# Second attention with values stationary in column bands and denominators summed on GpSimd

### Which function is being tuned?

```python
q = (tgt @ Wq.T).reshape(b, t, H, HD).transpose(0, 2, 1, 3)   # H = 16, HD = 16
k = (src @ Wk.T).reshape(b, s, H, HD).transpose(0, 2, 1, 3)   # s = 77
v = (src @ Wv.T).reshape(b, s, H, HD).transpose(0, 2, 1, 3)
scores = jnp.einsum('bhtd,bhsd->bhts', q, k) / np.sqrt(HD)
scores = jnp.where(attention_mask[:, None, None, :], scores, -jnp.inf)
attn = jax.nn.softmax(scores, axis=-1)
out = jnp.einsum('bhts,bhsd->bhtd', attn, v)
out = out.transpose(0, 2, 1, 3).reshape(b, t, d)
return out @ Wo.T
```

### What was edited?

The values of a pair of heads become the stationary side, 32 columns wide, in four bands of output partitions, and the turned probabilities move past them, so the output comes already turned. The ones columns go; GpSimd adds up each head's 77 exponentials in a tree of seven additions (VectorE does it for the last tile). VectorE takes the reciprocals, ScalarE spreads them over 16 columns for each head, TensorE turns them, and VectorE multiplies them into the output between the two halves of the soft-max of a later tile. The mask is put into the scores by four one-row bfloat16 products instead of ScalarE's copies.

```diff
+BLOCKS = [(0, 0), (1, 1), (2, 2), (3, 3), (1, 0), (2, 1), (3, 2), (4, 3)]
+BW = 2 * HD
...
+def key_chunk(c):
+
+    return min(HALF * (c // 5) + P * (c % 5), HK - P)
+
+
+def value_pieces():
+
+    for h in range(H):
+        half, first = h // 8, NK * (h % 8)
+        for n, (c, pair) in enumerate(BLOCKS):
+            if pair == h % 8 // 2:
+                a, z = max(first, P * c), min(first + NK, P * c + P, HALF)
+                if a < z:
+                    yield h, 8 * half + n, HALF * half + a - key_chunk(5 * half + c), a - first, z - a
...
+        tree = cut(masks, 1600, [H, 32]); wide = cut(masks, 2112, [H, HD])
...
-        va = cut(late, B * 2 * HALF, [B, KC, 3, HD + 1])
-        lw = B * 2 * HALF + B * KC * 3 * (HD + 1)
+        va = cut(late, B * 2 * HALF, [B, 2 * len(BLOCKS), BW])
...
+            for h, block_n, row, token, n in value_pieces():
+                sp.dma_start(va[row:row + n, :, block_n, HD * (h % 2):HD * (h % 2) + HD],
+                             vtok[token:token + n, :, HD * h:HD * h + HD]).then_inc(q["ld_va"], 16)
...
-            for n in range(7, len(NORMS)):
-                reciprocal_roots(n)
+
+            def denominators(t):
+
+                s3 = sc[t % 2].rearrange("p (h t) -> p h t", h=H)
+                after(pool, q["a_den"], t)
+                pool.wait_ge(q["a_exp"], t + 1)
+                seq(nc.gpsimd.tensor_tensor(tree, s3[:, :, 0:32], s3[:, :, 32:64], ALU.add))
+                seq(nc.gpsimd.tensor_tensor(tree[:, :, 0:13], tree[:, :, 0:13], s3[:, :, 64:NK], ALU.add))
+                for n in (16, 8, 4, 2):
+                    seq(nc.gpsimd.tensor_tensor(tree[:, :, 0:n], tree[:, :, 0:n], tree[:, :, n:2 * n], ALU.add))
+                after(pool, q["a_rden"], t)
+                nc.gpsimd.tensor_tensor(den[:], tree[:, :, 0], tree[:, :, 1], ALU.add).then_inc(q["a_den"], 1)
+
+            for t in range(T - 1):
+                denominators(t)
+                if t in (4, 8, 13):
+                    reciprocal_roots({4: 7, 8: 8, 13: 9}[t])
+            reciprocal_roots(10)
...
-                        w = min(P, HK - P * c)
+                        a, w = (P * c, min(P, HK - P * c)) if pre == "n" else (key_chunk(c), P)
                         last = tr(ps[0:w, first + (k + j) % 2, P * (c - c0):P * (c - c0) + P],
-                                  sc[k % 2][:, P * c:P * c + w])
+                                  sc[k % 2][:, a:a + w])
...
-            for r in range(4):
-                last = mm(ps[:, r, 0:4 * NK], ones_bf[0:1, :], spread(mrow[0], 1, [1, 4, NK]))
-            last.then_inc(q["a_mask"], 1)
...
-                    pe.wait_ge(q["a_att"], n - 2)
+                    pe.wait_ge(q["a_wide"], n - 2)
                     for m in range(KD):
-                        last = tr(ps[:, 7, D + P * m:D + P * m + P], att[:, P * m:P * m + P])
+                        last = tr(ps[:, 7, D + P * m:D + P * m + P],
+                                  wide[:, 8 * m:8 * m + 8, :].rearrange("p h e -> p (h e)"))
                 last.then_inc(q["a_tx"], 1)
...
+                    pe.wait_ge(q["a_att"], n - 2)
                     for m in range(KD):
                         last = mm(ps[:, 7, D:2 * D], xa[:, KD + m, :], wo1s[:, m, :], m == 0, m == KD - 1)
...
-            def scores1(i, k, seeded=True):
+            def scores1(i, k):
                 t = 2 * i + k
                 p = k % 2
                 pe.wait_ge(q["a_q"], t + 1)
+                for r in range(4):
+                    if r % 2 == 0:
+                        after(pe, q["a_sub"], 4 * t - 2 + r)
+                    mm(ps[:, r, 0:4 * NK], ones_bf[32 * r:32 * r + 1, :],
+                       spread(seed[32 * r:32 * r + 1, p, :], 1, [1, 4, NK]))
                 for m in range(2):
                     for r in range(4):
-                        if m == 0 and seeded:
-                            pe.wait_ge(q["a_seed"], 4 * t - 3 + r)
                         rows = slice(32 * r, 32 * r + 32)
                         last = mm(ps[:, r, PW * m:PW * m + PW], qT[p][rows, m, :], kb1[rows, p, m, :],
                                   False, True, skip_group_check=True)
...
                 after(pe, q["a_att"], t)
-                for c in range(KC):
-                    if c % 4 == 0:
-                        pe.wait_ge(q["a_pt"], 3 * t + c // 4 + 1)
-                    h0, n = heads_of(c)
-                    last = mm(ps[:, 6, 17 * h0:17 * (h0 + n)], pt[p][:, c, :], va[:, p, c, 0:n, :],
-                              c == 0, True, skip_group_check=True)
+                for half in range(2):
+                    for n, (c, pair) in enumerate(BLOCKS):
+                        if (half, n) in ((0, 0), (0, 4), (1, 0)):
+                            pe.wait_ge(q["a_pt"], 3 * t + 2 * half + n // 4 + 1)
+                        last = mm(ps[BW * pair:BW * pair + BW, 6, P * half:P * half + P],
+                                  va[:, p, 8 * half + n, :], pt[p][:, 5 * half + c, :], n < 4, n >= 4)
                 last.then_inc(q["a_pv"], 1)
...
+            def widen(i, k):
+
+                n = 2 * i + k
+                act.wait_ge(q["a_rden"], n - 2)
+                act.wait_ge(q["a_tx"], n)
+                copy(wide, spread(rden[:], 2, [P, H, HD])).then_inc(q["a_wide"], 1)
...
-            def seeds(i, k, bands):
-
-                t = 2 * i + k
-                for u in bands:
-                    a, z = BANDS[u]
-                    act.wait_ge(q["a_sub"], 4 * t - 3 + u)
-                    copy(ps[:, u, 0:NK * (z - a)].rearrange("p (h t) -> p h t", t=NK),
-                         spread(seed[:, k % 2, :], 1, [P, z - a, NK])).then_inc(q["a_seed"], 1)
-
             def step1(i, k, p1=True, p2=True, nxt=True):
+                if p2:
+                    widen(i, k + 1)
                 if nxt or p2:
                     ev_columns(i, k + 1, nxt, p2)
                 if p1:
                     ev_pt(i, k - 1, "a", (0, 1))
                 if nxt:
-                    seeds(i, k + 1, (0, 1))
                     ev_q(i, k + 1)
-                    seeds(i, k + 1, (2,))
                 if p1:
                     ev_pt(i, k - 1, "a", (2,))
                 if nxt:
-                    seeds(i, k + 1, (3,))
                     exps(i, k, "a", HD ** -0.5)
...
+                        after(dve, q["a_den"], t - 1)
                         v.tensor_tensor(o, src, spread(top, 3, [P, 2, 4, NK]), ALU.subtract).then_inc(q["a_sub"], 2)
+                        if u == 0 and between is not None:
+                            between()
...
+            def recip1(i, k):
+
+                t = 2 * i + k
+                dve.wait_ge(q["a_den"], t + 1)
+                after(dve, q["a_wide"], t)
+                v.reciprocal(rden[:], den[:]).then_inc(q["a_rden"], 1)
+
             def att1(i, k):
 
                 t = 2 * i + k
                 dve.wait_ge(q["a_pv"], t + 1)
-                o = ps[:, 6, 0:H * (HD + 1)].rearrange("p (h e) -> p h e", e=HD + 1)
-                seq(v.reciprocal(rden[:], o[:, :, HD]))
-                dve.wait_ge(q["a_tx"], t + 3)
-                v.tensor_tensor(att.rearrange("p (h e) -> p h e", e=HD), o[:, :, 0:HD],
-                                spread(rden[:], 2, [P, H, HD]), ALU.mult).then_inc(q["a_att"], 1)
+                dve.wait_ge(q["a_xt"], t + 4)
+                v.tensor_tensor(xa[:, KD:2 * KD, :], ps[:, 6, 0:D].rearrange("p (m t) -> p m t", m=KD),
+                                xa[:, KD:2 * KD, :], ALU.mult).then_inc(q["a_att"], 1)
...
-                att1(i, k - 2)
-                soft(i, k, "a")
-                res1(i, k - 2, last)
+                recip1(i, k - 2)
+                soft(i, k, "a", lambda: att1(i, k - 2))
                 if nxt:
                     xn0(i, k + 2, "a")
+                res1(i, k - 2, last)
                 norm_stats(tile_of(i, k - 2))
...
+            s3 = sc[1].rearrange("p (h t) -> p h t", h=H)
+            dve.wait_ge(q["a_exp"], T)
+            dve.wait_ge(q["a_rden"], T - 1)
+            seq(v.tensor_reduce(den[:, 0:8], s3[:, 0:8, :], AX.X, ALU.add))
+            dve.wait_ge(q["a_exp"], T + 1)
+            v.tensor_reduce(den[:, 8:H], s3[:, 8:H, :], AX.X, ALU.add).then_inc(q["a_den"], 1)
+            recip1(TB - 1, 1)
```

More of the change, by code:

```diff
@@ L229, in build @@
         csum = cut(late, B * 2 * PW, [KD, NG])
-        va = cut(late, B * 2 * HALF, [B, KC, 3, HD + 1])
-        lw = B * 2 * HALF + B * KC * 3 * (HD + 1)
+        va = cut(late, B * 2 * HALF, [B, 2 * len(BLOCKS), BW])
+        lw = B * 2 * HALF + B * 2 * len(BLOCKS) * BW
         wq1s = cut(late, lw, [KD, D]); wo1s = cut(late, lw + 512, [KD, D])
@@ L259, in build @@
         yo = [cut(masks, 1600 + 256 * p, [D]) for p in range(4)]
-        seed = cut(masks, 3700, [B, NK])
+        seed = masks[:, 3700:3700 + NK].bitcast(BF16).rearrange("p (b t) -> p b t", b=B)
         wrs = sb("w_router", [KD, 32])
@@ L289, in build @@
```

(59 more changed lines are left out.)

### What does the profiler show before the change?

One profiled execution on the slowest core, in us unless ns is written; L12 is line 12 of the kernel. 1 busy time (PEld: TensorE's weight loads), 2 busy tenths in 40 slices (PEclk: granted clock), 3 DMA queues, 4 the chain that ended last, 5 costly groups with the idle time before them and its releaser, 6 DMA issues.

```text
span 685.2 us, 11758 instructions
## 1 busy us (share of the span) xinstructions
PE 669.4 (98%) x3826; PEld 468.1 (68%) x3827; DVE 397.3 (58%) x988; ACT 314.7 (46%) x629; POOL 138.2 (20%) x118
## 2 busy tenths in 40 slices
PE   8999999999999999999999999999999999999995
PEld 7777677777764443599999845666655877777774
DVE  4788977878833534888887739322344444444421
ACT  3455345335445556576777633111243444444530
POOL 3100000000000000740000000664023233334334
PEclk9999999999999999999999999999999999999998
DMA  9761000000015000000066100332463666667553
GB/s 293 207 228 49 0 1 0 0 0 0 1 62 184 0 1 8 1 2 1 2 240 251 64 30 8 118 118 86 157 175 52 172 178 177 177 176 176 153 115 39
DMA packets 54102, 63.46 MB, mean 93 GB/s; under 512 B 11390, under 2 KB 38096, under 8 KB 54062
## 3 DMA queue, kind: packets, MB, share of 16 engines
q1 hardware_dynamic: 46142, 52.68, 23.4%
q0 software_dynamic: 7920, 10.27, 9.0%
HBM read 46.12 MB, written 16.65 MB: 92 GB/s over the span
## 4 chain that ended last, share of the span: by engine, by line
PE 94%; DVE 2%; ACT 1%; issue 1%; DMA 1%; POOL 0%; POOLq 0%; SPq 0%; DVEq 0%; ACTq 0%
PE ps L587 84%; PE ps L590 11%; DMA early<-in_wk 1%; DVE stats L1827 1%; POOL out_rows L545 0%; ACT work L1353 0%; DVE x_rows L2104 0%; POOLq L137 0%; DVE work L1960 0%; DVE maxes L1958 0%; DVE mean_var L1840 0%; ACT middle L1387 0%; DVE early L1866 0%; DVE masks L1915 0%; ACT work L1430 0%
## 5 line engine op out<-in xcount | busy, mean ns | idle before, releaser
L587 PE MATMUL ps<-middle,work 128*128 128x256 f32 (+5 forms) x856 | 173.4, 411 | 1.1 <-ACT work L1353 0.8
L1353 ACT ACTIVATE work<-ps 128x512 f32<-128x512 f32 (+3 forms) x205 | 80.6, 436 | 147.3 <-PE ps L590 136.4
L587 PEld LDWEIGHTS ps<-middle,work 128*128 128x128 f32 (+1 forms) x856 | 113.1, 163 | 49.1 <-issue 30.2
L587 PE MATMUL ps<-late,work 32*128 32x154 f32 (+4 forms) x848 | 113.2, 356 | 0.6 <-ACT work L1353 0.6
L545 POOL DMA_INDIRECT out_rows<-masks x43 | 67.7, 1574 | 140.3 <-DMA out_rows<-masks 60.9
L587 PE MATMUL ps<-work,late 128*128 128x256 f32 (+1 forms) x416 | 83.0, 352 | 0.0
L587 PEld LDWEIGHTS ps<-late,work 128*128 128x128 f32 (+2 forms) x848 | 78.2, 176 | 6.3 <-issue 2.6
L587 PEld LDWEIGHTS ps<-work,late 128*128 128x128 f32 x416 | 69.4, 190 | 15.3 <-issue 7.0
L590 PE MATMUL ps<-consts_sb,work 128*128 128x128 f32 (+1 forms) x552 | 77.4, 275 | 1.4 <-DVE work L1830 0.7
L587 PE MATMUL ps<-early,late 128*128 128x512 f32 (+2 forms) x192 | 77.8, 608 | 0.3 <-ACT early L1503 0.3
L590 PEld LDWEIGHTS ps<-consts_sb,work 128*128 128x128 f32 (+1 forms) x552 | 63.7, 140 | 17.7 <-issue 9.7
(11 more groups left out here) (245 smaller groups left out, 809.5 us busy)
## 6 DMA issues: line engine op xcount, KB each, us to landing
late<-in_w SPq DMA_DIRECT2D x36, 512.0 KB, 4.4
early<-in_w SPq DMA_DIRECT2D x16, 512.0 KB, 10.6
expert_rows<-work SPq DMA_DIRECT2D x34, 130.0 KB, 2.7
work<-expert_rows SPq DMA_DIRECT2D x34, 130.0 KB, 2.9
middle<-in_w SPq DMA_DIRECT2D x8, 512.0 KB, 8.2
out_rows<-x_rows SPq DMA_DIRECT2D x4, 512.0 KB, 3.0
x_rows<-in_x SPq DMA_DIRECT2D x2, 768.0 KB, 10.6
late<-in_ws SPq DMA_DIRECT2D x3, 512.0 KB, 3.9
```

Source lines behind the costliest of these rows:

```text
L587: return nc.tensor.matmul(o, l, r, start=start, stop=stop, **kw)
L1353: return nc.scalar.activation(o, i, ACT.Copy)
```

### How fast was the old version?

| what | before |
| --- | --- |
| time, median of 3 (lowest to highest) | 687.25 us (687.06 to 691.75) |
| span of the profiled execution | 685.2 us |
| busy over the span: PE, DVE, ACT, POOL | 669.4, 397.3, 314.7, 138.2 us |
| busy in 350 to 360 us, of 10 us: PE, DVE, ACT, POOL | 10.00, 8.58, 7.00, 1.02 us |
| busy in 310 to 320 us, of 10 us: PE, DVE, ACT, POOL | 10.00, 8.89, 7.02, 0.00 us |
| chain that ended last, share of PE | 94% |

### What did the forecast say?

It took TensorE, busy 10.00 of every 10 us in the second attention, as the bound. Shorter steps gave 5 x 0.75 + 8 x 0.4 = 7 us, less 3 for stalls and the last sum: 682.5 us, range 674 to 693.

### Faster or slower?

Change in run time: +0.75%.

The changed kernel takes 692.64 us (median of 8 runs, 690.26 to 699.96) against 687.08 us for the kernel before beside it: a ratio of 1.0075, with a 95% interval from 1.0046 to 1.0104. It is slower by about 5.6 us; the profiled execution spans 688.7 instead of 685.2 us.

A forecast was written before the change was run, and what follows sets the result against it.

The forecast's parts named there:

- The step that failed: GpSimd's sums in the second attention: 4.3 us, with gaps 5.0 a tile, just under a step, with three reciprocal roots queued behind.
- The bands: TensorE's values in the second attention: 32 overlapping passes at about 0.03 us, 1.0 us a tile, 1.25 us saved.
- The mask: One-row mask products on TensorE in the second attention: they add some 0.3 us a tile.
- The steps: Second attention's loop: 5.7 us a step, 6.3 in eight that finish a feed-forward row, against about 6.5 and 6.7.
- GpSimd's tree: GpSimd's seven dependent additions per tile in the second attention: estimated 4.3 us, with gaps 5.0.
- The prediction's slower case: GpSimd's additions take 1 us each, 7 us a tile sets the pace: about 697 us; slower by over 1%, chance 0.19.
- The roots: Three reciprocal roots queued behind GpSimd's sums in the second attention: 2 to 3 us of stalls.
- The end: Last tile of the second attention: its sum on VectorE costs about 1 us.

### Why was the prediction wrong?

The forecast was 682.5 us, a gain of 4 to 5; the time was 692.64, a loss of 5.6. That 692.64 still lies inside the stated range of 674 to 693 us is luck: the wait that made it was in none of the forecast's terms.

**The main cause is one wait at the start of the attention.** GpSimd works in the order of its program, and when the first denominators were due it still had some 7.5 us of feed-forward updates in front of them. VectorE's first reciprocal idled 8.18 us and TensorE 7.73. With the first tile's sum alone put on VectorE the kernel took 685.91 us, 6.7 less than the changed kernel; with the first two sums put ahead of the last update on GpSimd itself it took 686.88, 5.8 less. So it is the place in the queue, not the engine, that cost this.

**The step that failed.** The prediction asked only whether GpSimd's sums fit into a step, and put behind them three reciprocal roots. It left out what GpSimd was doing when the first sum was due, and so put the wait for that sum at nothing; it was 8.18 us. The table of before shows GpSimd idle from 310 to 320 us and nearly so from 350 to 360. The window in which the first steps of the attention lie was another matter (us, then PE, PEld, DVE, ACT, POOL busy with counts, then TensorE's clock):

```profile
290.00:300.00 10.00, 9.91 (x96) 8.91 (x97) 8.87 (x12) 8.74 (x19) 8.03 (x7) 1.00 0.01 2
```

GpSimd was busy for 8.03 of these 10 us, and no engine then waited for it. As the old kernel took its denominators out of TensorE's product, that work was off the critical path; the change put it on.

**The clock, not foreseen.** After its 7.73 us of idling TensorE worked at a granted clock of 0.50 and 0.55 in the next two stretches of 2 us, at or near the lower of its two levels (1.2 of 2.4 GHz). With the idle time filled by products that nobody reads, the clock stayed at 1.00 and that step was 1.3 us shorter, so in that step the wait cost more than its length. The median fell from 692.64 to 690.54 us, but the intervals of the two kernels overlap, and with the clock kept up and the wait left in the kernel is still slower than before (690.54 against 687.33 us, a ratio of at least 1.0036): the clock alone does not make the loss.

**The bands: right in kind, a little dearer.** The prediction gave 1.0 us a tile for 32 passes in four column bands instead of 2.25 us for 20 passes with the probabilities stationary; they took 1.23 us. Eight projection passes that also move 128 columns, but use the whole array, take 1.14 us in the same step, 0.14 us each; so 0.04 us a pass means that bands run beside each other. The Trainium skill says the same under "TensorEngine Tiling (Array Packing)", section "Key Properties": different tiles can load weights and multiply in parallel. The trace agrees.

**The mask: right.** 0.3 us a tile predicted, 0.32 measured.

**The steps: right.** 5.7 us in the loop and 6.3 in the eight steps that finish a feed-forward row were predicted; output products follow each other by 5.6 and 6.18 us, where before it was 6.4 and 6.65 (the prediction had read 6.5 and 6.7, and 10.00 busy us of every 10 for TensorE, which were 9.91 and 9.38 where the attention begins and ends). The first, the thirteenth and the last output product, before and after:

```profile
299.29 1.03 PE L587 MATMUL ps<-late,work 128*128 128x256 f32 x4
...
378.26 1.03 PE L587 MATMUL ps<-late,work 128*128 128x256 f32 x4
...
394.19 1.03 PE L587 MATMUL ps<-late,work 128*128 128x256 f32 x4
```

```profile
306.33 1.03 PE L623 MATMUL ps<-late,work 128*128 128x256 f32 x4
...
379.78 1.08 PE L623 MATMUL ps<-late,work 128*128 128x256 f32 x4
...
396.75 1.10 PE L623 MATMUL ps<-late,work 128*128 128x256 f32 x4 [0.40 <-DVE work L2178]
```

From the first to the thirteenth the kernel before takes 378.26 - 299.29 = 78.97 us and the changed one 379.78 - 306.33 = 73.45: 5.5 us gained. With the 1.0 us lost from there to the last, these steps together gave 4.5 us in the profiled runs, which is the 4 to 5 that were forecast for the whole.

**GpSimd's tree: right in kind, a little too long.** The seven additions take 3.9 us, from 1.30 for 512 elements down to 0.23 for 16, and 4.3 with the gaps; 5.0 was estimated. The prediction's slower case, 1 us for each addition whatever its size, did not come about; the slower outcome came by another way.

**The roots: about the size, by another way.** The prediction had three reciprocal roots stall the sums behind them, for 2 to 3 us. Two of the three steps with a root lasted 6.88 instead of 6.18 us, 1.4 us together, but not because a sum was late: from 285 to 400 us VectorE waited for a sum of GpSimd only twice, 8.18 us at the start and 1.30 at the end. The timeline of the first of the two steps shows what came ahead of the reciprocal instead:

```profile
328.31 0.38 DVE L1872 BATCH_NORM_AGGREGATE mean_var<-stats 128x2 f32<-128x6 f32 x4
328.72 0.17 DVE L1874 TENSOR_SCALAR var_eps<-mean_var 128x4 f32<-128x4 f32 x1
328.80 0.25 DVE L2171 RECIPROCAL rden<-den 128x16 f32<-128x16 f32 x1
...
329.63 0.44 PE L626 MATMUL ps<-consts_sb,masks 128*128 128x128 f32 x2 [0.98 <-ACT masks L1389]
```

VectorE prepares the root's input, 0.38 and 0.17 us, ahead of the reciprocal, so TensorE waits 0.98 us for the widened reciprocals, where the step before had 0.27. That the forecast's stalls and these are of a like size is chance.

**The end.** The prediction put the last tile's sum on VectorE at about 1 us. From the thirteenth output product to the last the changed kernel lost 396.75 - 379.78 - (394.19 - 378.26) = 1.0 us. What made it was not taken apart: VectorE's two sums take 1.6 us there, and the third root stood ahead of the fifteenth sum, for which the reciprocal waited 1.30 us. With that root moved behind the sum, and the first tile's sum on VectorE, the kernel took 684.71 us against 685.91 without the move, but the intervals overlap and the end is as long as in the changed kernel, 16.97 us. So the third root is not shown to cost anything.

**The account of the profiled runs.** The changed kernel was 7.0 us late at the first output product, gained 5.5 in twelve steps, lost 1.0 at the end of the attention and the remaining 0.9 of the 3.5 us between the spans behind it. The 0.9 us were not traced to anything; from the last output product to the end of the span, code that no run changed, the six kernels took 291.0 to 292.0 us in their profiled runs.

**What stays open.** With the first tile's sum on VectorE the kernel is not clearly faster than before (685.91 against 687.33 us); with the third root moved as well it is (684.71 us, a ratio of 0.9962, at most 0.9974), by 2.6 us and not by the 4 to 5 forecast. In its profiled run the first of the two led the kernel before by 5.8 us near the end of the loop and by 3.3 at the last output product. TensorE had waits of 0.93, 1.67 and 0.78 us there, and its granted clock was 0.83 from 380 to 390 us. The runs of that kernel lay between 683.2 and 691.8 us: the four fastest had a mean granted clock of 0.994 to 0.997, the five slowest 0.989 to 0.993. That the clock makes the scatter was not tried.

### What carries over to other kernels?

When work goes to an idle engine, look not only at its pace in the steady state but at what stands in its queue when the first piece is due: its busy time in the window where the new stage begins shows it, even if nothing waited for it before. Work that no one waited for gets onto the critical path through the order of the program alone, and the two cures tried here, another engine for the first turn and an earlier place in the queue, gave back 6.7 us and 5.8. A cure that moves work to another time can make it meet something else, so count the whole stage after it and not the one wait. A wait of TensorE can also cost what its clock loses behind it.

### What did the runs show of the hardware that was not expected?

After 7.73 us with nothing to do TensorE ran at about half its clock, and the eight transposes that take 1.04 us took 1.92. It does not take so long a wait: with the first two sums ahead of the last update the clock was 0.50 behind a wait of 1.62 us, and with the first sum on VectorE it was 0.50 behind waits of 0.93, 1.67 and 0.78 us, while the changed kernel kept 1.00 beside waits of 0.92, 1.69 and 0.78.

GpSimd's additions have little fixed cost: 0.23 us for 16 elements a partition and 1.30 for 512, and they kept these times beside a VectorE that was busy for 8.4 to 9.3 of 10 us. The reverse does not hold for all of VectorE's work: its normalising operation on 128x256 takes 0.41 us in the loop, but 1.34 and 1.42 us beside GpSimd's updates at the start of the attention in the kernel before, and the 0.17 us operation on 128x8 took 1.11 beside a sum. No run takes this apart.
